# A gated attention and expert kernel: new order within an attention step, and both stages in one block

**Trace summary.** One profiled execution on the slowest core, in us unless ns is written; L12 is line 12 of the kernel. 1 busy time (PEld: TensorE's weight loads), 2 busy tenths in 40 slices (PEclk: granted clock), 3 DMA queues, 4 the chain that ended last, 5 costly groups with the idle time before them and its releaser, 6 DMA issues.

```text
span 575.5 us, 12038 instructions
## 1 busy us (share of the span) xinstructions
PE 506.7 (88%) x3223; PEld 416.4 (72%) x3224; DVE 290.3 (50%) x708; ACT 250.7 (44%) x660; POOL 209.2 (36%) x238
## 2 busy tenths in 40 slices
PE   4898989889720999899999999998999999999992
PEld 3677767677510777778888888887788888888871
DVE  1657778777651685863333333349533333333330
ACT  1557576665701684753232323248523232323230
POOL 5313454644253385671212121217741212121212
PEclk9999999999975899999999999999999999999997
DMA  8742122211123897651112121264311111111111
GB/s 269 253 153 69 66 75 67 83 56 38 38 82 77 317 319 244 216 145 27 27 27 27 27 27 27 27 192 113 79 29 27 29 28 28 27 28 31 27 21 18
DMA packets 27003, 49.86 MB, mean 87 GB/s; under 512 B 3296, under 2 KB 23904, under 8 KB 24928
## 3 DMA queue, kind: packets, MB, share of 16 engines
q1 hardware_dynamic: 17968, 32.18, 16.9%
q0 software_dynamic: 7296, 9.47, 9.9%
q10 hardware_dynamic: 1712, 7.88, 4.2%
HBM read 36.76 MB, written 12.75 MB: 86 GB/s over the span
## 4 chain that ended last, share of the span: by engine, by line
PE 61%; issue 2%; DVE 1%; DMA 1%; ACT 1%; POOL 0%; DVEq 0%; SPq 0%; POOLq 0%; ACTq 0%
PE ps_g L1033 19%; PE ps_u L1033 19%; PE ps_y L1049 11%; PE ps_t L1039 5%; PE ps_y L1048 5%; PE ps_x L1023 1%; PE ps_y L1051 1%; DMA out<-y_out,ids 1%; DVE meta L1179 1%; DVE x_lo L1181 1%; ACT x_hi L1107 1%; DMA xb<-expert_rows 0%; POOL out L1235 0%; POOL y_out L1251 0%; DVEq L1099 0%
## 5 line engine op out<-in xcount | busy, mean ns | idle before, releaser
L1186 DVE TENSOR_TENSOR act_s<-silu,ps_u 128x512 f32<-128x512 f32 x76 | 52.1, 686 | 177.4 <-ACT silu L1111 177.4
L1111 ACT ACTIVATE silu<-ps_g 128x512 f32<-128x512 f32 x76 | 45.4, 597 | 191.1 <-PE ps_u L1033 191.1
L1049 PE MATMUL ps_y<-w_dn,a_hi 128*128 (+1 forms) x312 | 117.3, 404 | 1.0 <-DVE y_ring L1197 1.0
L1250 POOL CAST ids<-meta 128x1 int32 x39 | 10.2, 261 | 201.1 <-DVE y_ring L1197 191.6
L1048 PE MATMUL ps_y<-w_dn,a_lo 128*128 (+1 forms) x273 | 79.6, 292 | 0.0
L1235 POOL DMA_INDIRECT out<-y_out,ids x40 | 64.3, 1608 | 30.7 <-POOL y_out L1251 30.4
L1033 PE MATMUL ps_g<-w_hi,x_hi 128*128 128x512 f32 x152 | 62.2, 409 | 8.0 <-DVE x_lo L1181 8.0
L1049 PEld LDWEIGHTS ps_y<-w_dn,a_hi 128*128 128x128 f32 x312 | 58.8, 189 | 9.7 <-DVE y_ring L1197 1.2
L1033 PE MATMUL ps_g<-w_hi,x_lo 128*128 128x512 f32 x152 | 61.0, 401 | 0.0
L1033 PE MATMUL ps_u<-w_hi,x_hi 128*128 128x512 f32 x152 | 61.0, 401 | 0.0
L1033 PE MATMUL ps_u<-w_lo,x_hi 128*128 128x512 f32 x152 | 60.5, 398 | 0.0
(11 more groups left out here) (155 smaller groups left out, 911.9 us busy)
## 6 DMA issues: line engine op xcount, KB each, us to landing
raw<-in_w_experts SPq DMA_DIRECT2D x8, 2048.0 KB, 8.7
raw<-in_w_experts ACTq DMA_DIRECT2D x7, 1024.0 KB, 5.2
xb<-expert_rows SPq DMA_DIRECT2D x39, 129.0 KB, 2.1
x_all<-in_x SPq DMA_DIRECT2D x16, 128.0 KB, 2.6
out<-x SPq DMA_DIRECT2D x16, 128.0 KB, 1.7
ctx_s<-in_ctx_t SPq DMA_DIRECT2D x15, 128.0 KB, 2.1
expert_rows<-pad_rows SPq DMA_DIRECT2D x8, 129.0 KB, 3.0
mask_s<-in_mask SPq DMA_DIRECT2D x8, 128.0 KB, 2.2
```

The costliest lines, as they stand in the source:

```text
L1049: ins = pe.matmul(ps_y2[:, :], a_hi[c][:, n, :], w, start=(k == 0), stop=(k == KI - 1))
L1111: act.activation(silu[c][:, :], ps_g[c][:, :], ACT.Silu).then_inc(silu_ok, 1)
L1186: dve.tensor_tensor(act_s[c][:, :], silu[c][:, :], ps_u[c][:, :], ALU.mult).then_inc(act_ok, 1)
L1250: pool.tensor_copy(ids[:, :], meta[:, bass.ds(at(), 1), 1:2].rearrange("p a b -> p (a b)")).then_inc(ids_ok, 1)
```

**Starting point.**

- time, median of 3 runs: 579.4 us (578.62 to 581.31)
- profiled execution, its own time / its span: 577.27 us / 575.5 us
- TensorE busy, whole span: 506.7 us (88%)
- VectorE, ScalarE, GpSimd busy, whole span: 290.3, 250.7, 209.2 us
- TensorE, VectorE, ScalarE busy, 80 to 100 us (attention): 17.82, 16.00, 13.37 of 20 us
- TensorE busy, 165 to 185 us (between the stages): 0.77 of 20 us
- granted TensorE clock, 165 to 190 us: 0.50

**Computes.**

```python
# x: 16 rows of 128 tokens, 256 wide; ctx: the same shape
x = x + tanh(g_xattn) * attention(layernorm(x), ctx, ctx, mask)   # 8 heads of 32, masked softmax over 128 keys
x = x + tanh(g_ffn) * experts(layernorm(x))                       # 8 experts, each token goes to 2 of them

def experts(x):
    bids = sigmoid(x @ conf_w.T + conf_b) * wealth
    top, chosen = top_k(bids, 2)
    weights = softmax(top)
    # sum over the 2 chosen experts e of weight * ((silu(x @ gate_w[e].T) * (x @ up_w[e].T)) @ down_w[e].T)
```

**Patch.** Within a step, TensorE now does keys, values and the first half of the transposed weights at the end of the step ahead, the transpose of the second normalisation (x2t) behind the queries, and the scores ahead of the weighted sum. VectorE makes the first normalisation and its statistics a step earlier, the second normalisation later in its step, and the maxima of the scores ahead of the weighted sum's scaling. ScalarE rounds its weight piece ahead of the exponentials and not behind them. The widened reciprocals are made by a tensor_tensor (the maximum of an operand with itself) in place of a copy. Both stages lie in one block: the engines run from one list into the other, a semaphore tells that the expert stage may use the memory of the attention stage, and five tiles of the expert stage have memory of their own.

```diff
-        with ExitStack() as a_ctx:
-            phase_a(nc, a_ctx, locals())
-        with ExitStack() as b_ctx:
-            phase_b(nc, b_ctx, locals())
+        ctrl_ok, left_a = sem("ctrl_ok"), sem("left_a")
+        early = early_tiles(sb)          # meta, silu0, act_s1, a_hi0, a_lo0
+        with ExitStack() as a_ctx:
+            first = phase_a(nc, a_ctx, locals())
+        second = phase_b(nc, whole, locals())
+        block = whole.enter_context(nc.Block())
+        @block.sync
+        def _(sp):
+            first["sync"](sp)
+            second["sync"](sp)
...
@@ sync, end of the attention stage
+        for r in range(ROWS_RING):
+            sp.wait_ge(rows_st[r], 64 * len(range(r, NP, ROWS_RING)))
+        sp.sem_inc(left_a, 1)
@@ gpsimd, end of the attention stage
-        for r in range(ROWS_RING):
-            pool.wait_ge(rows_st[r], 64 * len(range(r, NP, ROWS_RING)))
@@ scalar, attention
         def step(k):
-            if is_row(k - 2):
-                norm_2_turned(k - 2)
             if is_row(k):
-                values(k)
                 norm_1_turned(k)
             if is_row(k - 1):
                 turned_1(k - 1)
+            if is_row(k - 2):
+                norm_2_turned(k - 2)
+            if is_row(k - 1):
                 sums_turned(k - 1)
+            if k % 2 == 0 and 4 <= k and k // 2 - 2 < GU_PIECES:
+                ...
+                round_piece(act, gu_piece(0, k // 2 - 2), gu_hi)
             if is_row(k - 2):
                 confidence(k - 2)
...
-            if k % 2 == 0 and 4 <= k and k // 2 - 2 < GU_PIECES:
-                ...
-                round_piece(act, gu_piece(0, k // 2 - 2), gu_hi)
             if is_row(k):
                 turned_0(k)
+            if is_row(k + 1):
+                values(k + 1)
@@ tensor, attention
         def step(k):
-            if is_row(k):
-                keys(k)
-                values(k)
-            if is_row(k - 1):
-                pe.wait_ge(exp_ok, 2 * k - 1)
-                after(pe, rt_ok, k - 1)
-                weights_turned(k - 1, 0, ps_t0, t0_ps)
-            if is_row(k - 2):
-                pe.wait_ge(xn2_ok, k - 1)
-                after(pe, ez_ok, k - 2)
-                turned(ps_x2t, rows[...], x2t_ps)
-            if back_pair(k) is not None:
-                slots(back_pair(k))
             if is_row(k):
...
                 masks(k)
                 pe.wait_ge(xn_ok, k + 1)
                 after(pe, t0_ok, k)
                 turned(ps_xt, xn[:, k % 2, :], xt_ps)
+            if back_pair(k) is not None:
+                slots(back_pair(k))
             if is_row(k - 1):
                 pe.wait_ge(exp_ok, 2 * k)
-                after(pe, x2t_ok, k - 1)
+                after(pe, ez_ok, k - 2)
                 weights_turned(k - 1, 1, ps_t1, t1_ps)
             if is_row(k):
                 queries(k)
+            if is_row(k - 2):
+                pe.wait_ge(xn2_ok, k - 1)
+                pe.wait_ge(t1_ok, min(k, B))
+                after(pe, ez_ok, k - 2)
+                turned(ps_x2t, rows[...], x2t_ps)
             if is_row(k - 1):
                 sums_turned(k - 1)
-                attended(k - 1)
             if is_row(k):
                 scores(k)
+            if is_row(k - 1):
+                attended(k - 1)
             if is_row(k - 2):
                 confidence(k - 2)
+            if is_row(k + 1):
+                keys(k + 1)
...
             if is_row(k - 1):
                 attention_out(k - 1)
+            if is_row(k + 1):
+                values(k + 1)
+            if is_row(k):
+                pe.wait_ge(exp_ok, 2 * k + 1)
+                after(pe, rt_ok, k)
+                weights_turned(k, 0, ps_t0, t0_ps)
@@ vector, attention: new order of a step, between the small operations of a pair
+            sums(k - 1); sums_wide(k - 1); norm_2(k - 2); queries_keys(k); tops(k); attended(k - 1); norm_1(k + 1)
+            residual(k - 1); stats_2(k - 1); stats_1(k + 3); moments_2(k - 1); moments_1(k + 3); variance_2(k - 1)
-            norm_2(k - 2); norm_1(k); sums(k - 1); sums_wide(k - 1); queries_keys(k); attended(k - 1); tops(k)
-            residual(k - 1); stats_2(k - 1); stats_1(k + 2); moments_2(k - 1); moments_1(k + 2); variance_2(k - 1)
@@ expert stage
     def tensor(pe):
+        pe.wait_ge(ctrl_ok, 1)
...
     def gpsimd(pool):
+        pool.wait_ge(left_a, 1)
         pool.memset(y_out[:, :], 0.0).then_inc(ids_ok, 1)
```

More of the change, by code:

```diff
@@ L116, in rest_of_piece, with _, early_tiles @@
             eng.tensor_tensor(lo, src, hi.bitcast(F32), ALU.subtract).then_inc(done, 1)
+        ctrl_ok, left_a = sem("ctrl_ok"), sem("left_a")
+        b_ctx = whole
+        early = early_tiles(sb)
         with ExitStack() as a_ctx:
-            phase_a(nc, a_ctx, locals())
-        with ExitStack() as b_ctx:
-            phase_b(nc, b_ctx, locals())
+            first = phase_a(nc, a_ctx, locals())
+        w_hi.append(sb("w_hi1", [P, GU], F32R))
+        w_lo.append(sb("w_lo1", [P, GU], F32R))
+        second = phase_b(nc, whole, locals())
[4 more added lines that the diff above has]
+            second["sync"](sp)
+        @block.tensor
+        def _(pe):
+            first["tensor"](pe)
+            second["tensor"](pe)
+        @block.scalar
+        def _(act):
+            first["scalar"](act)
+            second["scalar"](act)
+        @block.vector
+        def _(dve):
+            first["vector"](dve)
+            second["vector"](dve)
+        @block.gpsimd
+        def _(pool):
+            first["gpsimd"](pool)
+            second["gpsimd"](pool)
+def early_tiles(sb):
+    return {
+        "meta": sb("meta", [P, META, 2]),
+        "silu": [sb("silu0", [P, CH])],
+        "act_s": [sb("act_s1", [P, CH])],
+        "a_hi": [sb("a_hi0", [P, KC, P], F32R)],
+        "a_lo": [sb("a_lo0", [P, KC, P], F32R)],
+    }
 def phase_a(nc, a_ctx, g):
@@ L136, in ps @@
         return a_ctx.enter_context(nc.psum_tensor(name, shape, dt))
-    def sem(name):
-        return a_ctx.enter_context(nc.semaphore(name))
+    sem = g["sem"]
+    ctrl_ok, left_a = g["ctrl_ok"], g["left_a"]
     NP = B // 2
@@ L213, in phase_a @@
      t0_ps, t1_ps, t0_ok, t1_ok, rt_ps, rt_ok, att_ps, att_ok, y_ps, x1_ok) = (sem(n) for n in (
-        "mask_ok", "norm1", "var1", "pow1_ok", "xn_ok", "xt_ps", "xnt_ok", "q_ps", "qk_ok", "v_ps", "v_ok", "s_ps",
+        "mask_ok", "norm1", "var1", "pow1_ok", "xn_ok", "xn_turned", "xnt_ok", "q_ps", "qk_ok", "v_ps", "v_ok", "s_ps",
         "ntop_ok", "exp_ok", "rinv_ok", "t0_ps", "t1_ps", "t0_ok", "t1_ok", "rt_ps", "rt_ok", "att_ps", "att_ok",
@@ L217, in phase_a @@
     (norm2, var2, pow2_ok, xn2_ok, x2t_ps, x2t_ok, z_ps, ez_ok, choice, best_ok, gap_ok, oh_ok, ratio_ok, slot_ps,
-     slot_ok, weigh, token_ok, pos_ok, counts_ps, ctrl_ok, dve_end) = (sem(n) for n in (
+     slot_ok, weigh, token_ok, pos_ok, counts_ps, dve_end) = (sem(n) for n in (
         "norm2", "var2", "pow2_ok", "xn2_ok", "x2t_ps", "x2t_ok", "z_ps", "ez_ok", "choice", "best_ok", "gap_ok",
-        "oh_ok", "ratio_ok", "slot_ps", "slot_ok", "weigh", "token_ok", "pos_ok", "counts_ps", "ctrl_ok", "dve_end"))
+        "oh_ok", "ratio_ok", "slot_ps", "slot_ok", "weigh", "token_ok", "pos_ok", "counts_ps", "dve_end"))
     N_CONST = 3
@@ L239, in phase_a, with sync @@
     STEPS = range(0, B + 4)
-    block = a_ctx.enter_context(nc.Block())
-    @block.sync
-    def _(sp):
+    def sync(sp):
         def load_x(b):
@@ L269, in _ @@
         load_x(3)
+        load_x(4)
         sp.wait_ge(const_pool, 2)
@@ L279, in step @@
                 load_ctx(k + 3)
-            if is_row(k + 4):
-                load_x(k + 4)
+            if is_row(k + 5):
+                load_x(k + 5)
             if k % 2 == 0 and is_row(k + 4):
@@ L300, in _, with gpsimd @@
             sp.wait_ge(x1_st[p], 16 * len(range(p, B, X1_RING)))
-    @block.gpsimd
-    def _(pool):
+        for r in range(ROWS_RING):
+            sp.wait_ge(rows_st[r], 64 * len(range(r, NP, ROWS_RING)))
+        sp.sem_inc(left_a, 1)
+    def gpsimd(pool):
         pool.memset(ident[:, :], 0.0).then_inc(const_pool, 1)
@@ L382, in step @@
                 rstd_2(k - 1)
-            if k % 2 == 1 and is_row(k + 1):
-                rstd_1((k + 1) // 2)
+            if k % 2 == 0 and is_row(k + 2):
+                rstd_1((k + 2) // 2)
             if k % 2 == 0 and is_row(k + 2):
@@ L395, in _, with scalar @@
             step(k)
-        for r in range(ROWS_RING):
-            pool.wait_ge(rows_st[r], 64 * len(range(r, NP, ROWS_RING)))
-    @block.scalar
-    def _(act):
+    def scalar(act):
         act.dma_start(ctx_s[:, 0, :, :], ctx_t[0, :, :, :]).then_inc(ctx_ld[0], 16)
@@ L463, in step @@
                 turned_1(k - 1)
+            if is_row(k - 2):
+                norm_2_turned(k - 2)
+            if is_row(k - 1):
                 sums_turned(k - 1)
+            if k % 2 == 0 and 4 <= k and k // 2 - 2 < GU_PIECES:
+                if k == 4:
```

(97 more changed lines are left out.)

**Outcome.** New time over old: 0.9937, so faster.

The changed kernel takes 574.23 us (median of 6 runs, 573.78 to 577.36) against 578.41 us before (577.8 to 581.31, the runs of the prediction and those beside the new ones): a ratio of 0.9937, 95% interval 0.9917 to 0.9957. It is faster, by 4.2 us, and the time forecast was 566 us. The profiled execution took 573.88 us, its span is 572.1 us. The two profiled executions, both at a mean granted clock of 0.969, are 3.4 us apart; the other executions of the kernel before were granted 0.959 to 0.969 and those of the changed kernel 0.967 to 0.969, so the traces account for 3.4 of the 4.2 us.

A forecast was written before the change was run, and what follows sets the result against it. TensorE was taken to bound both stages. From 579.4 us, 10 us for the attention stage's waits and 4 us for the seam came off, giving about 566 us, between 558 and 573 us 8 times in 10.

The forecast's parts named there:

- 10 us in the attention stage: Attention stage: 15.5 us of TensorE waiting removed, less 0.35 us of new idle time in each of 16 steps.
- 4 us at the seam: Between the stages: scatter lands near 178 us, expert load follows within half a microsecond; about 4 us gained.
- the wait for the normalised rows: Attention steps: TensorE's wait for rows VectorE writes, 15.5 us in 16 waits, was expected to go.
- a new wait of an estimated 0.35 us per step: Attention steps: first normalisation's transpose waits for ScalarE to copy the first half of the weights from the same bank.
- ScalarE's rounding of a weight piece: Attention steps: the rounding was expected to fit into ScalarE's idle time ahead of the exponentials; no size given.
- all else of those 15.5 us would be time: Attention stage: the removed wait, less only 0.35 us per step over 16 steps, counted as about 10 us gained.
- with one block no engine has to leave: Seam: no engine leaves and enters again, so the expert stage's first load comes sooner; about 4 us.
- the expert stage keeps its length: Expert stage, behind the seam: its own length was forecast unchanged.
- The way to the other side: Attention steps: VectorE delays the queries' and keys' copy, scores 0.7 us later per step, time near 586 us; slower 0.04.

**Why the prediction was wrong.**

The forecast was 566 us, from 10 us in the attention stage and 4 us at the seam. The kernel got faster, as forecast, but by 4.2 us.

**What set the outcome.** Two costs were missing from the sum: other waits took most of what the removed one left, and merging the blocks moved a cost of the seam to the end of the program.

With the new order, but each stage in a block of its own, the kernel took 571.59 us, against 578.05 before: 6.5 us less, of which its trace shows 5.6 up to the last result. 2.85 us lie ahead of the last scatter and come from the new order. 1.62 lie between that scatter and the first load: in this kernel too SyncE, and not GpSimd, waits for the scatters to land, so GpSimd's drain at the end of the block runs while they land. 0.94 come at the start of the expert stage, where the granted clock is back at its upper level 3.1 us after the first gate matmul and not 5.2; the last 0.2 come later. No run has that other wait with the old order and two blocks, so this division is read from traces.

The one block costs 2.6 us of the gain (574.23 against 571.59); with it and the old order the kernel took 578.42 us, no gain. The loss is GpSimd's drain at the end. A block's end makes GpSimd drain, and that takes 0.083 us for each indirect DMA since its last drain: 2.69 us for 32 at the seam and 3.33 us for 40 at the end before, 5.95 us for 72 at the end now. At the seam it can run under the landing of the scatters; at the end nothing covers it. With one drain put behind the last scatter, still in one block, the last drain took 3.33 us and the kernel 570.72 us.

**Right: the wait for the normalised rows goes.** It fell from 15.5 us in 16 waits to 2.2 us in two. But two of the 16, 3.6 us, lay behind the last row's scores and were no part of the repeated step; the 2.2 us that are left lie there. **Right in kind, too large in the sum:** a new wait of an estimated 0.35 us per step for the copy of the first half of the weights. It came as 0.29 us in the plain step shown, but the waits listed for it are nine with 2.6 us, and not 16 with 5.6 us, and four with 1.2 us stood there before. **Right:** ScalarE's rounding of a weight piece fits ahead of the exponentials. In one such step it runs from 104.84 to 105.90 us, and the maxima that the exponentials need end at 106.84.

**The step that failed first: that all else of those 15.5 us would be time.** The estimate counted one new wait and took the rest as gained: 10 us. The 15 steps from the first maxima to the last gave back 1.65 us, and the last scatter came 2.73 us earlier. A plain step (one in which GpSimd works on no weight piece, nor in the step ahead of it) went from 8.95 us at most to 8.73. TensorE's waits show where the rest went: the removed one is 13.3 us shorter, but the one for the copy of queries and keys grew by 5.4 us, that for the scaled weighted sum by 2.5, that for the exponentials at the masks by 0.7 and the foreseen one by 1.4, which leaves 3.3 us. Three of these four were not in the estimate. The largest came from the reordering itself: the old list had the weighted sum, 0.64 us of TensorE's time, between queries and scores, and behind that and two short transposes VectorE's 0.69 us for the copy of queries and keys were hidden. With the weighted sum behind the scores each plain step waits 0.35 us there. And even that gap could not be had back alone: with the weighted sum ahead of the scores again the kernel took 574.45 us, as TensorE then waits for the exponentials at the masks. The loop of scores, maxima, exponentials and masks is almost as long as TensorE's own list. Taking the maxima over half of the keys, which halves VectorE's part of that loop, left plain steps at 8.73 us; both edits together brought them to 8.32 and the kernel to 566.1 us. That this is the time forecast for the change alone is chance.

**The other step that failed: that with one block no engine has to leave.** The seam was forecast to give 4 us. From the last scatter to the first load it gave 2.84 us (7.78 to 4.94), and 2.6 us came back as an end of the program that is longer by as much. The engines still leave the block once, and GpSimd's drain there took 5.95 us, as long as those of both stages together (2.69 and 3.33).

**Right:** the expert stage keeps its length, 365.45 us from its first result (VectorE's write of a block's output) to its last, where it was 365.63.

**The way to the other side did not happen.** The fear was that VectorE, with the second normalisation ahead of the copy of queries and keys, would hold that copy up and make the kernel slower. It does not. All of the 13.8 us that VectorE is idle ahead of that copy from 20 to 160 us is ended by TensorE's queries.

**What the new order did not remove: four long steps.** In four of the steps GpSimd computes what rounding left of a weight piece, and the step is longer: 9.58 us before, 9.70 now. In the timeline before, the widened reciprocals' copy stood against it:

```profile
111.68 2.36 POOL L116 TENSOR_TENSOR w_lo<-raw,w_hi 128x1024 fp32r<-128x1024 f32 x1
...
112.08 2.11 DVE L673 COPY rinv_w<-rinv 128x256 f32<-128x256 f32 x1
```

In the timeline after, a running sum of 8 elements does:

```profile
113.03 2.34 POOL L116 TENSOR_TENSOR w_lo<-raw,w_hi 128x1024 fp32r<-128x1024 f32 x1
...
113.41 1.98 DVE L825 TENSOR_TENSOR run<-run,oh_b 128x8 bf16<-128x8 bf16 x1
```

Both VectorE instructions end with GpSimd's (at 114.19 and 114.04, 115.39 and 115.37); undisturbed, the copy takes 0.29 to 0.58 us and the sum 0.15. So the stall only met another instruction, this time right ahead of the maxima. The Trainium skill (SBUF — State Buffer, SBUF: two separate sides) has VectorE and GpSimd share a pair of ports that one of them holds for a whole instruction, also against a VectorE instruction with two SBUF inputs where GpSimd's reads SBUF. Both traces agree: GpSimd's instruction starts first and reads SBUF, VectorE's ends with it, and the running sum has two SBUF inputs. It was not tried to take the weight piece away, so the price of the four steps is read from the traces alone: with the shorter steps that follow them, they average 9.07 us against 8.73 (before, 9.26 against 8.94).

**What to carry to other kernels.**

A wait at the head of an engine's list was worth no more here than the distance to the next loop: add up that loop (here scores, maxima, exponentials, masks) before the wait is put down as gained, and look at what the moved instruction used to hide. Where two loops are nearly equally long, try the edits for both together, since each alone shows little. When blocks are merged, ask what their ends did; a drain of GpSimd after many indirect DMAs belongs where something else is being waited for.

**What had not been expected of the hardware.**

The length of GpSimd's drain went with the indirect DMAs issued since the drain before, 0.083 us for each, even where all of them had landed; the first drain of the program, with none ahead of it, took 0.19 us. With 72 of them, all of which GpSimd or SyncE had already seen land, it took 5.954 us, the same to the last digit in the five executions with one block and no drain at the seam. Shown are 32, 40 and 72 DMAs; that it is the number and not the bytes is likely (the two stages' DMAs are of 258 and 256 columns, so the runs do not tell these apart).
